# Eight adjacency transposes move to VectorE, the sections of a graph network are regrouped, and the last product is computed in halves

## The edit

The transposes of jobs 24 to 31 (both graphs of the fourth pair) go from TensorE to VectorE, which takes four of them before the first section and four within it. The first sections are put in another order: LINEAR 0 and LINEAR 1 come ahead of MEAN 3. Sections of three products stand where CHEB0 turns into CHEB1 and CHEB1 into CHEB2, and a third `pt_sb` buffer holds the rows. The products and folds of a section now have orders of their own. The loads and stores keep nodes two by two, so that the columns that are transposed lie two elements apart where they lay four apart. A MEAN product waits column block by column block. The last product is computed, folded, normalised and stored in two halves of the nodes. The weights' set-up is split, and its buffers lie in `z`.

```diff
 FIRST = [(MEAN, 0), (MEAN, 1), (MEAN, 2)]
 SECTIONS = [
-    [(MEAN, 3), (LINEAR, 0)], [(LINEAR, 1), (LINEAR, 2)],
-    [(LINEAR, 3), (CHEB0, 0)], [(CHEB0, 1), (CHEB0, 2)],
-    [(CHEB0, 3), (CHEB1, 0)], [(CHEB1, 1), (CHEB1, 2)],
-    [(CHEB2, 0), (CHEB1, 3)], [(CHEB2, 1), (CHEB2, 2)],
-    [(CHEB2, 3), (CONV, 0)], [(CONV, 1), (MEAN, 4)],
-    [(CONV, 2), (MEAN, 5)], [(CONV, 3), (MEAN, 6)],
-    [(MEAN, 7), (LINEAR, 4)], [(LINEAR, 5), (LINEAR, 6)],
-    [(LINEAR, 7), (CHEB0, 4)], [(CHEB0, 5), (CHEB0, 6)],
-    [(CHEB0, 7), (CHEB1, 4)], [(CHEB1, 5), (CHEB1, 6)],
-    [(CHEB2, 4), (CHEB1, 7)], [(CHEB2, 5), (CHEB2, 6)],
-    [(CHEB2, 7), (CONV, 4)], [(CONV, 5), (CONV, 6)], [(CONV, 7)],
+    ([(LINEAR, 0)], [[(MEAN, 2)]]),
+    ([(LINEAR, 1)], [[(LINEAR, 0), (LINEAR, 1)]]),
+    ([(MEAN, 3), (LINEAR, 2)], [[(LINEAR, 2), (MEAN, 3)]]),
+    ([(CHEB0, 0), (CHEB0, 1)], [[(CHEB0, 0), (CHEB0, 1)]]),
+    ([(LINEAR, 3), (CHEB0, 2)], [[(CHEB0, 2), (LINEAR, 3)]]),
+    ([(CHEB0, 3), (CHEB1, 0), (CHEB1, 1)], [[(CHEB0, 3), (CHEB1, 0), (CHEB1, 1)]]),
+    ([(CHEB1, 2), (CHEB2, 0), (CHEB1, 3)], [[(CHEB1, 2), (CHEB1, 3), (CHEB2, 0)]]),
+    ([(CHEB2, 1), (CHEB2, 2)], [[(CHEB2, 1), (CHEB2, 2)]]),
+    ([(CHEB2, 3), (CONV, 0)], [[(CONV, 0), (CHEB2, 3)]]),
+    ([(CONV, 1), (MEAN, 4)], [[(CONV, 1), (MEAN, 4)]]),
+    ([(CONV, 2), (MEAN, 5)], [[(CONV, 2), (MEAN, 5)]]),
+    ([(CONV, 3), (MEAN, 6)], [[(CONV, 3), (MEAN, 6)]]),
+    ([(MEAN, 7), (LINEAR, 4)], [[(MEAN, 7), (LINEAR, 4)]]),
+    ([(LINEAR, 5), (LINEAR, 6)], [[(LINEAR, 5), (LINEAR, 6)]]),
+    ([(LINEAR, 7), (CHEB0, 4)], [[(LINEAR, 7)]]),
+    ([(CHEB0, 5), (CHEB0, 6)], [[(CHEB0, 4), (CHEB0, 5), (CHEB0, 6)]]),
+    ([(CHEB0, 7), (CHEB1, 4), (CHEB1, 5)], [[(CHEB0, 7), (CHEB1, 4), (CHEB1, 5)]]),
+    ([(CHEB1, 6), (CHEB2, 4), (CHEB1, 7)], [[(CHEB1, 6), (CHEB1, 7), (CHEB2, 4)]]),
+    ([(CHEB2, 5), (CHEB2, 6)], [[(CHEB2, 5), (CHEB2, 6)]]),
+    ([(CHEB2, 7), (CONV, 4)], [[(CONV, 4), (CHEB2, 7)]]),
+    ([(CONV, 5), (CONV, 6)], [[(CONV, 5), (CONV, 6)]]),
 ]
-PRODUCTS = FIRST + [step for section in SECTIONS for step in section]
-
-
-def fold_order(section):
-
-    return [step for step in section if step[0] != CHEB2] + [step for step in section if step[0] == CHEB2]
-
-
-FOLDED = FIRST + [step for section in SECTIONS for step in fold_order(section)]
+LAST = (CONV, 7)
+PRODUCTS = FIRST + [step for products, _ in SECTIONS for step in products] + [LAST]
...
-EARLY = 32
-JOBS_IN = [0, 0, 2, 6, 6, 6, 4, 0, 2, 3, 3] + [0] * 12
-JOBS = [list(range(EARLY + sum(JOBS_IN[:k]), EARLY + sum(JOBS_IN[:k + 1]))) for k in range(len(SECTIONS))]
-CENTRE_IN = {4: 4, 5: 5, 6: 6, 7: 7}
-
-
-def uses_in(section):
-
-    uses = [("mix", q) for s, q in section if s == CHEB2]
-    for step in fold_order(section):
+for section_products, section_groups in SECTIONS:
+    STACKED += [step for step in section_products if step[0] == CHEB2]
+    STACKED += [("x", q) for s, q in folds_of(section_groups) if s == CHEB0]
+    STACKED += [step for step in folds_of(section_groups) if step[0] in (CHEB0, CHEB1)]
+
+
+
+
+EARLY = 24
+FIRST_LATER = 28
+JOBS_IN = [4, 1, 0, 3, 5, 8, 7, 0, 2, 3, 3] + [0] * 10
+IN_WAIT = [4] + [1] * 20
+JOBS = [list(range(FIRST_LATER + sum(JOBS_IN[:k]), FIRST_LATER + sum(JOBS_IN[:k + 1]))) for k in range(len(SECTIONS))]
+CENTRE_IN = {5: 4, 6: 5, 7: 6, 8: 7}
...
-    a_view = adj.rearrange("b (p t) m -> b p t m", p=P)
+    a_view = adj.rearrange("b (u p v) m -> b p u (v m)", u=2, v=2)
+    x_view = x.rearrange("(q g) (u p v) f -> q g p u (v f)", g=2, u=2, v=2)
+    out_view = out.rearrange("(q g) (u p v) f -> q g p u (v f)", g=2, u=2, v=2)
+
 
 
     group = 32
     groups = P // group
-    a_blocks = adj.rearrange("b (i r t) (j m) -> b j r t i m", i=groups, r=group, m=P)
-    x_view = x.rearrange("(q g) (p t) f -> q p g (t f)", g=2, p=P)
-    out_view = out.rearrange("(q g) (p t) f -> q p g (t f)", g=2, p=P)
+    a_blocks = adj.rearrange("b (k r v) (j m) -> b j r v k m", r=group, v=2, m=P)
+    x_blocks = x.rearrange("(q g) (i u r v) f -> q g u i r (v f)", g=2, u=2, r=group, v=2)
+    out_blocks = out.rearrange("(q g) (i u r v) f -> q g u i r (v f)", g=2, u=2, r=group, v=2)
...
-        pt_sb = [sb(f"pt_sb{k}", [P, nodes]) for k in range(2)]
+        pt_sb = [sb(f"pt_sb{k}", [P, nodes]) for k in range(ROWS_T)]
...
-            return job >= EARLY or job % rows in (2, 5)
+            return job >= EARLY or job % rows in ((5, 7) if job < rows else (0, 2))
...
+        def block_of(c):
+
+            first = c // 2 * 2 * P + c % 2
+            return slice(first, first + 2 * P - 1, 2)
...
                 for j in range(groups):
-                    own = to[j * group:(j + 1) * group, :, :].rearrange("r t (i m) -> r t i m", m=P)
-                    sp.dma_start(own, a_blocks[b, j]).then_inc(a_loaded[b % A_BUFS], 16)
+                    own = to[j * group:(j + 1) * group, :, :].rearrange("r t m -> r (t m)")
+                    sp.dma_start(own.rearrange("r (v k m) -> r v k m", v=2, m=P), a_blocks[b, j])\
+                        .then_inc(a_loaded[b % A_BUFS], 16)
...
-                    if q < SLOTS:
-                        pe.wait_ge(at_by_act, act_jobs(q * rows + rows - 1))
-                    pe.wait_ge(at_by_dve, dve_jobs(q * rows + rows - 1))
...
+                    if s == MEAN:
+
+                        job = q * rows + tiles + c
+                        if q < SLOTS:
+                            pe.wait_ge(at_by_act, act_jobs(job))
+                        pe.wait_ge(at_by_dve, dve_jobs(job))
...
-                        pe.wait_ge(folds_set, 8)
-                    weigh(bank_of(use), pt_sb[pt_of(s, q)], fold_1 if s == LINEAR else fold_3, narrow)\
+                        pe.wait_ge(folds_set, 4)
+                    weigh(bank_of(use), rows_t_of(s, q), fold_1 if s == LINEAR else fold_3, narrow)\
                         .then_inc(bank_filled, 1)
...
-            keep_busy(10)
+            keep_busy(4)
             turn_half(1, 0)
             turn_half(1, 1)
-            product(MEAN, 0)
-            for job in range(8, 16):
-                turn(job)
-            fold(MEAN, 0)
-            product(MEAN, 1)
-            for job in range(16, 24):
-                turn(job)
-            use = ("w1", 0)
-            wait_taken(pe, use)
-            pe.wait_ge(weights_loaded, 16 * 8)
-            nc.tensor.transpose(bank_of(use)[:, 0:feat], w1_rows[:, :], ident[0:feat, 0:feat]).then_inc(bank_filled, 1)
-            fold(MEAN, 1)
+            for q in range(2):
+                product(MEAN, q)
+                for job in range(8 * q + 8, 8 * q + 11):
+                    turn(job)
+                if q == 1:
+                    use = ("w1", 0)
+                    wait_taken(pe, use)
+                    pe.wait_ge(weights_loaded, 16 * 8)
+                    nc.tensor.transpose(bank_of(use)[:, 0:feat], w1_rows[:, :], ident[0:feat, 0:feat])\
+                        .then_inc(bank_filled, 1)
+                fold(MEAN, q)
+                for job in range(8 * q + 11, 8 * q + 16):
+                    turn(job)
             product(MEAN, 2)
-            for job in range(24, 32):
-                turn(job)
-            fold(MEAN, 2)
-
-            for section in SECTIONS:
-                for step in section:
+
+            def last_product(s, q, h):
+
+                n = PRODUCTS.index((s, q))
+                pe.wait_ge(pt_copied, copy_count(*PRODUCTS[n - 2 + h]))
+                pe.wait_ge(norm_done, norm_count(CHEB2, q))
+                half = slice(h * nodes // 2, (h + 1) * nodes // 2)
+                for c in range(tiles):
+                    for g in range(2):
+                        last = nc.tensor.matmul(pt[(n + h) % 2][g * feat:(g + 1) * feat, 0:nodes // 2],
+                                                xf[q % SLOTS][:, g * tiles + c, :], at[q % AT_SLOTS][:, g, c, half],
+                                                start=(c == 0), stop=(c == tiles - 1))
+                last.then_inc(product_done, 1)
+
+            def last_fold(s, q, h):
+                n = PRODUCTS.index((s, q))
+                use = ("half", h)
+                pe.wait_ge(pt_copied, copy_count(s, q) + h)
+                wait_taken(pe, use)
+                for t in range(tiles // 2):
+                    for half in range(2):
+                        own = slice(half * feat, (half + 1) * feat)
+                        last = nc.tensor.matmul(bank_of(use)[own, t * P:(t + 1) * P],
+                                                pt_sb[(n + h) % ROWS_T][:, t * P + half * feat:t * P + (half + 1) * feat],
+                                                fold_3[:, :], start=(t == 0), stop=(t == 1), skip_group_check=True)
+                last.then_inc(bank_filled, 1)
+
+            for products, fold_groups in SECTIONS:
+                folds = folds_of(fold_groups)
+                for step in products:
                     product(*step)
-                for s, q in section:
```

(284 more changed lines are left out.)

78 lines of the change are left out of this document (48 added, 30 removed).

## What the kernel has to compute

```python
# x: (16, 512, 64), A = adj: (16, 512, 512)
x = layernorm(x + (A / clip(sum(A, axis=2), 1)) @ x)            # MEAN
x = layernorm(x + (A @ x) @ W.T)                                # LINEAR
d = sum(A, axis=-1) ** -0.5
L = I - d[:, None] * A * d[None, :]
T = [I, L, 2 L T1 - T0, 2 L T2 - T1]
x = layernorm(x + sum_k (T[k] @ x) @ w2[k] + b2)                # CHEB0, CHEB1, CHEB2
x = layernorm(x + A @ (x @ w3) + b3)                            # CONV
```

## The kernel as it stood

| | before |
|---|---|
| median of 3 runs | 255.64 us (255.56 to 255.88) |
| profiled execution, its own time | 255.54 us |
| span in the trace | 253.6 us |
| TensorE matmul (PE) busy | 241.3 us, 95% |
| VectorE (DVE) busy | 156.0 us, 62% |
| ScalarE (ACT) busy | 103.3 us, 41% |
| GpSimd (POOL) busy | 107.4 us, 42% |
| mean granted TensorE clock | 0.992 of full speed |

### One profiled run, no edit

The page is one execution under the profiler, slowest core; times in us unless marked ns, Lnnn a source line. Parts: engine busy times, 40 slices in busy tenths (PEclk is TensorE's granted clock), DMA queues, the critical chain, the costliest instruction groups (busy, mean ns, idle before and its releaser), DMA issues.

```text
span 253.6 us, 3546 instructions
## 1 busy us (share of the span) xinstructions
PE 241.3 (95%) x1329; PEld 111.1 (44%) x1329; DVE 156.0 (62%) x256; ACT 103.3 (41%) x178; POOL 107.4 (42%) x97
## 2 busy tenths in 40 slices
PE   7899999999999999999999999999999999999970
PEld 6765673454444243333444344444434333334430
DVE  0436786767858998956969996667402205066462
ACT  2443574331575461543312222324557435333130
POOL 1420489299730000408256357699500002253752
PEclk9999999999999999999999999999999999999996
DMA  6999799300107999900010111000000000000112
GB/s 231 398 365 352 234 179 215 58 3 1 41 0 163 209 207 215 162 0 0 0 44 1 41 41 44 0 0 3 0 0 1 3 0 0 0 3 0 41 44 83
DMA packets 22960, 21.46 MB, mean 85 GB/s; under 512 B 1056, under 2 KB 21600, under 8 KB 22176
## 3 DMA queue, kind: packets, MB, share of 16 engines
q1 hardware_dynamic: 22688, 20.98, 32.8%
q0 software_dynamic: 256, 0.26, 0.3%
HBM read 19.14 MB, written 2.10 MB: 84 GB/s over the span
## 4 chain that ended last, share of the span: by engine, by line
PE 89%; ACT 4%; issue 2%; DMA 2%; POOL 1%; DVE 1%; POOLq 1%
PE pt L457 65%; PE ring L464 5%; PE ring L415 4%; PE ring L478 4%; PE ring L520 3%; PE ring L516 3%; PE ring L473 2%; PE ring L427 2%; PE ring L488 2%; DMA a_rows<-in_adj_dram 2%; ACT at L566 1%; POOL rstd L855 1%; ACT pt_sb L596 1%; ACT pt_sb L574 1%; POOLq L104 1%
## 5 line engine op out<-in xcount | busy, mean ns | idle before, releaser
L855 POOL TENSOR_TENSOR rstd<-var_eps,minus_half 128x8 f32<-128x8 f32 x32 | 52.2, 1644 | 125.1 <-DVE var_eps L727 125.1
L457 PE MATMUL pt<-at,z 128*64 128x512 f32 x384 | 85.4, 595 | 0.0
L457 PE MATMUL pt<-at,xf 128*64 128x512 f32 x256 | 57.5, 594 | 0.0
L574 ACT ACTIVATE pt_sb<-pt 128x512 f32<-128x512 f32 x40 | 23.9, 596 | 76.6 <-PE pt L457 76.4
L457 PEld LDWEIGHTS pt<-at,z 128*64 128x64 f32 x384 | 26.5, 137 | 50.0 <-issue 50.0
L735 DVE TENSOR_TENSOR xf<-y,rstd 128x512 f32<-128x512 f32 x32 | 25.8, 806 | 26.2 <-POOL rstd L855 26.2
L600 ACT ACTIVATE square<-y 128x512 f32<-128x512 f32 x32 | 20.2, 631 | 39.2 <-DVE y L722 26.9
L678 DVE STREAM_TRANSPOSE at<-a_rows 128x512 f32<-128x512 f32 x32 | 34.0, 1109 | 0.0
L457 PEld LDWEIGHTS pt<-at,xf 128*64 128x64 f32 x256 | 18.0, 137 | 32.1 <-issue 31.8
L457 PE MATMUL pt<-at,centred 128*64 128x512 f32 x128 | 29.1, 595 | 2.0 <-ACT at L566 1.5
L745 DVE TENSOR_TENSOR z<-ring,inv_sum 128x512 f32<-128x512 f32 x16 | 10.8, 688 | 30.6 <-PE ring L464 30.5
(11 more groups left out here) (73 smaller groups left out, 215.2 us busy)
## 6 DMA issues: line engine op xcount, KB each, us to landing
a_rows<-in_adj_dram SPq DMA_DIRECT2D x32, 256.0 KB, 6.7
a_rows<-in_adj_dram SPq DMA_DIRECT2D x6, 1024.0 KB, 7.6
a_rows<-in_adj_dram SPq DMA_DIRECT2D x4, 512.0 KB, 5.6
centred<-in_x_dram SPq DMA_DIRECT2D x8, 256.0 KB, 7.1
out_dram<-xf SPq DMA_DIRECT2D x8, 256.0 KB, 2.1
w_sb<-in_L_gnn_weight_dram POOLq DMA_DIRECT2D x2, 64.0 KB, 6.3
b_sb<-in_L_gnn_bias_dram POOLq DMA_DIRECT2D x2, 32.0 KB, 6.5
w_rows<-in_L_gnn_W_dram POOLq DMA_DIRECT2D x2, 16.0 KB, 5.4
```

Of the source, the lines that this page charges most:

```text
L457: last = nc.tensor.matmul(pt[n % 2][g * feat:(g + 1) * feat, :], source[:, g * tiles + c, :], at[q % AT_SLOTS][:, g, c, :], start=(c == 0) ...
L574: nc.scalar.activation(pt_sb[n % 2][:, :], pt[n % 2][:, :], ACT.Copy).then_inc(pt_copied, 1)
L855: nc.gpsimd.tensor_tensor(cols_of(rstd, q), cols_of(var_eps, q), minus_half[:, :], ALU.pow)\
```

## On the chip

The edit cost 3.8% of the run time.

The changed kernel takes 265.12 us (median of 4 runs, 264.95 to 266.28) where the kernel before takes 255.63: a ratio of 1.0378, 95% interval 1.0361 to 1.0396. It is 9.5 us slower, outside the predicted range (251.5 to 258.3). The profiled execution took 266.28 us, with a span of 264.5; before it was 253.6. It is the slowest of the four, 1.2 us above the median, so the stretches read from its trace add up to more than the 9.5 us.

The account below looks back on a forecast made before the run. The prediction took TensorE, busy 241.3 of 253.6 us, to bound the kernel. Gains of -8.8 and costs of +8.2 summed to -0.6, so 255.0 us, in a range of 251.5 to 258.3.

Parts of the forecast that it names:

- The order of CHEB0 3: Fourth pair's CHEB0, first product after its own LINEAR step's fold: TensorE stands about 5.3 us.
- the way to a worse result: VectorE reaches the fourth pair's turns two microseconds later and TensorE's two waits lower its clock: about 258 us.
- The tail: Residual, square, variance, root and scaling after the last product, done in halves: estimated -2.0 us.
- The start: First mean product starts as soon as its first column is evicted: -0.5 us.
- The transposes that left TensorE: Between third and fourth mean products, 5.0 us of transposes and eviction waits go, a 0.44 fold stays: -4.5 us.
- LINEAR 2's fold: LINEAR 2 is folded right behind its own product: +0.7 us.
- VectorE's lateness for the fourth mean product: VectorE's last added transpose ends near 46.7 us, while TensorE could begin the fourth mean product near 42: +2.2 us.
- the 252.5 it names: Better case: VectorE's transposes come early enough and the wait at the fourth mean product is nothing: 252.5 us.
- The groups of three: Sections of three products remove four gaps where two folds right behind the last product wait for a copy: -1.8 us.

## Looking back

### Why the prediction was wrong

The forecast was 255.0 us, in a range of 251.5 to 258.3; the changed kernel took 265.12, and the kernel before 255.6. Main cause: the change lost time in three places that have little to do with the work it moved. Each was removed alone from the changed kernel. With CHEB0 of the fourth pair put last of its three products it took 257.2 us (-7.9); with the stores of the later pairs addressed as 128 rows and not as 4 x 32, 259.38 (-5.7); with the later loads of x addressed so, 261.75 (-3.4). With all three, 249.63 us: what is left of the change is then 2.2% faster than the kernel before (255.56, ratio 0.9784, 0.9758 to 0.9809). The kernels with other addressing move the same bytes but put rows at other nodes, so their results are not the reference's; a layout that has both was not tried.

The steps that failed: the prediction followed the work of the engines and put the transfers at nothing, so that its gains at the tail (-2.0) and at the start (-0.5) became losses of 3.2 and 4.9 us (a part of the second stays open); and it priced the largest wait of TensorE (5.3) without the lower clock behind it (1.7). Its terms, one by one:

- **The order of CHEB0 3, CHEB0 of the fourth pair: right in kind and in its first size, too small in all.** The prediction had TensorE stand 5.3 us for the residual, square, variance, root and two scalings; it stood 5.43. It left out what follows such a wait. The granted clock behind it was 0.50, so 1.2 GHz, for at least 2.5 us (0.77 in the mean of the next 2.0), and the three products took 12.20 us where the same work took 10.45 in the later pairs and 10.52 with the order changed: 1.7 us more. The prediction named a fallen clock only as the way to a worse result, behind a lateness of VectorE that did not come.
- **The tail: a gain of 2.0 us forecast, a loss of 3.2 measured.** The prediction took 2.0 us off for the halves and gave the last store no term, as if it landed as before. The arithmetic did get shorter: from the end of the products of CONV 5 and 6 to the last scaling it took 11.6 us before (239.39 to 251.01) and 10.1 after (247.04 to 257.13), so -1.5. But from there to the end it went from 2.6 to 7.4 us. The new store writes [4, 32, 128] of the output; its traffic ran at a DMA share of 0.27 to 0.29 and 76 to 86 GB/s. Addressed as [128, 128], with as many stores and the same 512-byte runs, the share rose to 0.58 and the end came 2.4 us after the last scaling. The Trainium skill, "DMA: Bandwidth & Descriptors", section "Why a DMA increments its semaphore by 16 and not by 1", states the rule: a transfer uses the largest number of DMA engines up to 16 that divides the outermost dimension of size above one on both sides. For 4 and 128 that makes 4 of 16, and the shares of 0.27 to 0.29 agree. So does the count of small packets that came with each store, 4 in the changed kernel and 16 with 128 rows. The diff shows that dimension; the prediction did not read it.
- **The start: a gain of 0.5 us forecast, a loss of 4.9 found by the third mean product.** The sixth adjacency, sent out at 19.57 us, landed 11.0 us later, TensorE waited 2.7 us for it and did its 16 transposes in 3.48 us, at a clock of 0.54 (2.19 at the full one). The loads of x ahead of it have the same [4, 32, 128] view. Read as 128 rows, they left a wait of 0.3 us. The remaining part lies before the first mean product (13.34 us against 12.09): TensorE waited 1.9 us for the second adjacency, with six transposes of the identity fewer to fill the time, and its clock fell there too (0.67 between 10 and 15 us). This part differed from kernel to kernel (10.66 to 13.34 us), the traced run of the changed kernel being the latest; its cause was not isolated.
- **The transposes that left TensorE: right.** From the start of the third mean product to the end of the folds of LINEAR 2 and MEAN 3 the time went from 26.4 to 22.1 us, -4.3; the prediction had -4.5 for the transposes and waits that go and +0.7 for LINEAR 2's fold, which shows as a wait of 0.7, so -3.8.
- **VectorE's lateness for the fourth mean product: not there.** The prediction added 2.2 us at the old 1109 ns a transpose (with that wait at nothing its own sum gives 252.8, not the 252.5 it names). Each took 683 ns, and TensorE did not wait at that product, which it reached at 46.90 us; nor did it in the kernel with all three losses removed, where it reached it at 41.18. But 1.6 us of wait, which the prediction did not have, came at LINEAR 3, the next product of that pair, for the mean's scaling. 683 ns is about what several of VectorE's other 128x512 operations take here (684 to 692). The Trainium skill, "SBUF — State Buffer", section "Door 1: The DMA port swizzle (why `[64,N]` ≈ `[32,N]`)", says that reads hold full rate while at least two fall into one 16-byte line. The old view took one float32 of each 16 bytes and the new one takes two; 1109 against 683 ns agrees, though no run altered that alone.
- **The groups of three: right.** -1.8 was forecast. From the section that opens with CHEB0 of the eighth pair to the one that opens with CHEB2 of the sixth, the later pairs took 26.9 us before (183.37 to 210.31) and 26.0 after (191.99 to 217.97): -1.0. The same stretch of the first four pairs, with the order changed and the loads and stores spread, took 26.3 us (70.34 to 96.64) against 26.9 (73.32 to 100.25): -0.6. Together -1.6.

So the terms that were priced from rows of work held to within about half a microsecond, but for the 2.2; what was missed lay in the addresses of the transfers, in the clock behind a wait, in the wait at LINEAR 3 and in the part of the start that stays open.

### What to carry to other kernels

When a change reshapes a transfer, read the outermost dimension of both sides first: a split of 128 rows into 4 x 32 held the stores at a DMA share of 0.28 and cost 5.7 us, and it cost 3.4 us in loads that stood ahead of one that TensorE needed. In a kernel bound by one engine, follow each product back to the fold it waits for, and put between them work that is ready; reordering three products gave back 6.9 us in the traces and 7.9 between the medians. Count a wait of that engine with what its clock loses afterwards: here 5.4 us of wait cost about 1.7 us more.

### What the runs showed of the hardware that was not expected

- A store of [4, 32, 128] float32 ran at 76 to 86 GB/s at a DMA share of 0.27 to 0.29 and came with 4 packets under 512 bytes; with the same bytes as [128, 128] there were 16 such packets, and the tail reached 168 GB/s at 0.58.
- VectorE's 128x512 transpose took 683 ns with columns two elements apart, against 1109 ns with columns four apart; other things changed with it.
- TensorE's clock was at 0.50 for at least 2.5 us behind a wait of 5.4 us. Of three waits of about the same length for the sixth adjacency, two were followed by a lower clock, with 3.48 and 3.50 us for the 16 transposes (waits of 2.7 and 3.0 us), and one was not, with 2.19 us (2.9 us): so a wait of this length does not always lower it.
